# The experts' loops on TensorE: two nested hardware loops over expert and block written out as straight-line code

**Trace summary.** The page is one execution under the profiler, slowest core; times in us unless marked ns, Lnnn a source line. Parts: engine busy times, 40 slices in busy tenths (PEclk is TensorE's granted clock), DMA queues, the critical chain, the costliest instruction groups (busy, mean ns, idle before and its releaser), DMA issues.

```text
span 2857.9 us, 44532 instructions
## 1 busy us (share of the span) xinstructions
PE 2650.8 (93%) x14984; PEld 2305.6 (81%) x14984; DVE 1437.0 (50%) x2819; ACT 1153.2 (40%) x2829; POOL 835.2 (29%) x770
## 2 busy tenths in 40 slices
PE   6999999999996888888699999999999999999998
PEld 5888888888885777777588787887878878788787
DVE  5777877778765999999632121121221221112111
ACT  4666666666654555555342222222222222222222
POOL 2433333233316999999200000000280000000000
PEclk8999999999987999999799999999999999999999
DMA  6464655646443454444441111011230111001100
GB/s 136 76 103 87 98 96 88 106 79 98 86 68 93 120 146 128 138 136 126 156 143 59 60 59 54 7 59 60 80 121 22 60 60 59 30 31 59 60 15 15
DMA packets 129964, 234.02 MB, mean 82 GB/s; under 512 B 12312, under 2 KB 20792, under 8 KB 129824
## 3 DMA queue, kind: packets, MB, share of 16 engines
q1 hardware_dynamic: 125104, 223.12, 32.5%
q0 software_dynamic: 2560, 8.39, 0.9%
q10 hardware_dynamic: 2160, 0.53, 0.1%
HBM read 131.18 MB, written 50.50 MB: 64 GB/s over the span
## 4 chain that ended last, share of the span: by engine, by line
PE 49%; issue 1%; DMA 0%; DVE 0%; ACT 0%; SPq 0%; DVEq 0%; ACTq 0%
PE moe_bank L746 16%; PE moe_bank L745 16%; PE moe_bank L747 16%; DMA w_stage<-in_w 0%; DVE w_lo L1391 0%; SPq L1258 0%; SPq L1262 0%; DVE x_rows L1422 0%; ACT w_hi L1321 0%; DVE h_lo L1405 0%; SPq L1250 0%; ACT hid L1335 0%; ACT h_hi L1339 0%; DVE tile_sum L1354 0%; ACT w_hi L1322 0%
## 5 line engine op out<-in xcount | busy, mean ns | idle before, releaser
L1405 DVE TENSOR_TENSOR h_lo<-hid,h_hi 128x512 fp32r<-128x512 f32 x256 | 183.3, 716 | 1112.4 <-ACT h_hi L1339 1112.4
L1335 ACT ACTIVATE hid<-moe_bank,b_cols 128x512 f32<-128x512 f32 x256 | 176.7, 690 | 1058.2 <-PE moe_bank L747 1058.2
L746 PE MATMUL moe_bank<-z_lo,w_hi 128*128 128x512 f32 x1024 | 405.2, 396 | 14.7 <-issue 14.7
L745 PE MATMUL moe_bank<-z_hi,w_hi 128*128 128x512 f32 x1024 | 404.2, 395 | 9.0 <-issue 6.3
L747 PE MATMUL moe_bank<-z_hi,w_lo 128*128 128x512 f32 x1024 | 403.5, 394 | 0.0
L745 PE MATMUL moe_bank<-w_hi,h_hi 128*128 128x512 f32 x1024 | 398.5, 389 | 0.6 <-DVE h_lo L1405 0.6
L746 PE MATMUL moe_bank<-w_lo,h_hi 128*128 128x512 f32 x1024 | 398.3, 389 | 0.0
L747 PE MATMUL moe_bank<-w_hi,h_lo 128*128 128x512 f32 x1024 | 398.3, 389 | 0.0
L745 PE MATMUL conv_bank<-kv_hi,taps_hi 128*128 128x320 f32 (+1 forms) x640 | 202.9, 317 | 45.1 <-DVE terms L1015 21.8
L746 PEld LDWEIGHTS moe_bank<-z_lo,w_hi 128*128 128x128 f32 x1024 | 195.6, 191 | 57.8 <-issue 16.9
L745 PEld LDWEIGHTS moe_bank<-z_hi,w_hi 128*128 128x128 f32 x1024 | 195.4, 191 | 52.8 <-issue 12.1
(11 more groups left out here) (188 smaller groups left out, 5716.3 us busy)
## 6 DMA issues: line engine op xcount, KB each, us to landing
q_stack<-r_hi SPq DMA_DIRECT2D x64, 256.0 KB, 5.6
k_stack<-r_hi SPq DMA_DIRECT2D x64, 256.0 KB, 5.9
z_hi<-zT_d SPq DMA_DIRECT2D x16, 1024.0 KB, 7.6
z_lo<-zT_d SPq DMA_DIRECT2D x16, 1024.0 KB, 9.4
x_rows<-x_d SPq DMA_DIRECT2D x16, 1024.0 KB, 8.4
x_in<-in_x SPq DMA_DIRECT2D x16, 512.0 KB, 4.5
q_stack<-r_lo SPq DMA_DIRECT2D x32, 256.0 KB, 7.0
k_stack<-r_lo SPq DMA_DIRECT2D x32, 256.0 KB, 7.2
```

The lines of the kernel that those rows point to most:

```text
L745: pe.matmul(out, lhs[0], rhs[0], start=first, stop=False)
L746: pe.matmul(out, lhs[0], rhs[1], start=False, stop=False)
L1335: act.activation(hid[:, j % 2, :], h_bank[j % 4][:], ACT.Gelu_apprx_tanh, bias=b1_cols[:, e, j:j + 1]).then_inc(h_bank_free, 1)
L1405: dve.tensor_tensor(h_lo[:, j % 2, :], hid[:, j % 2, :], h_hi[:, j % 2, :].bitcast(F32), ALU.subtract).then_inc(h_low, 1)
```

**Starting point.**

| | us |
|---|---|
| median of three executions | 2866.52 (2862.31 to 2869.63) |
| the profiled execution, its own time | 2859.64 |
| its span, first to last instruction | 2857.9 |
| TensorE matmuls busy in the span | 2650.8 (93%) |
| VectorE, ScalarE, GpSimd busy | 1437.0, 1153.2, 835.2 |
| mean granted TensorE clock | 0.968 of full speed |

**Task.**

```python
router_logits = x @ gate_w.T                           # x: 4096 x 512, 8 experts
_, sel = jax.lax.top_k(router_logits.sum(axis=0), 2)   # two experts for all rows
rw = jax.nn.softmax(router_logits[:, sel], axis=1)
h = jax.nn.gelu(jnp.einsum('nd,kdf->knf', x, w1[sel]) + b1[sel][:, None, :])   # 512 -> 2048
y = jnp.einsum('knf,kfd->knd', h, w2[sel]) + b2[sel][:, None, :]               # 2048 -> 512
out = jnp.einsum('nk,knd->nd', rw, y)
```

**Modification.** The two `Fori` on TensorE become one Python loop over the same eight pairs, so that the 8 passes stand one after another in TensorE's stream. `it` is now a Python number, and so every wait compares with a constant. What is computed, the order of the matmuls, the tiles, the semaphores and the other engines' programs stay.

```diff
+import itertools
 from contextlib import ExitStack
...
             pe.wait_ge(b1_out, 1)
             pe.wait_ge(routed, 2)
 
-            with pe.Fori(0, 2) as e, pe.Fori(0, 4) as b:
+            for e, b in itertools.product(range(2), range(BLOCKS // 2)):
                 for parity in range(2):
-                    it = pe.snap(e * 8 + b * 2 + parity)
+                    it = e * BLOCKS + b * 2 + parity
 
                     def hidden(j):
                         if parity == 0:
```

**Forecast.** TensorE, with matmuls busy 93% of the span, was taken as the bound. Removing seven returns gave 37.0 us and all other terms nothing: 2866.5 - 37.0 = 2829.5 us, range 2820 to 2842.

**After the run.** New time over old: 0.9837, so faster.

The changed kernel takes **2820.53 us** (median of four executions, 2819.15 to 2823.82) against 2868.07 us for the kernel before beside it (2862.31 to 2872.57). The ratio is 0.9837, 95% interval 0.9817 to 0.9857: faster by 1.6%. The forecast was 2829.5 us, with a range from 2820 to 2842.

What follows compares the result with a forecast made beforehand.

Steps and rivals of the forecast that it cites:

- The loss at the returns: TensorE's seven loop returns in the experts: 37.0 us lost, 21.0 idle and 16.0 matmuls at slow clock, all removed.
- The cause: At each return of TensorE's experts loop, the body's head is fetched again on demand, which stops TensorE for about 3 us.
- rival C: Idle time belongs to waits at a pass's head, not the branch, and stays: 2865.5 us, chance 0.04.
- Register work and waits at nothing: Removing TensorE's register work and register-value waits inside experts passes gains nothing; upper bound 1 us in all.
- code in order at nothing: Eight experts bodies in TensorE's stream, fetched in order, cost nothing; upper bound 1 us.
- rival D: Straight-line code not fetched in time at the blocks' ends, stalling TensorE: 2942 us, chance 0.03.
- The other engines' returns at nothing: VectorE's and ScalarE's loop returns in the experts stay hidden behind their idle times of 3.27 and 6.80 us.
- rival B: VectorE's or ScalarE's returns now delay TensorE at output(0): 2839.5 us, at most 2855 with slow clock, chance 0.05.

Runs made afterwards that it cites:

- rounds_of_one: The changed kernel with each of the eight passes in a loop of one round, so no branch back is taken: 2823.68 us.
- pad_64: The kernel before, loops kept, with 64 increments of an unused semaphore ahead of them on TensorE: 2830.91 us, padding included.
- six_returns: The kernel before with the loop over the experts written out and the loop over the four pairs of blocks kept on TensorE: 2833.31 us.
- all_flat: The changed kernel with the loops of ScalarE and VectorE written out too: 2824.02 us.
- pad_256: The kernel before, loops kept, with 256 increments of an unused semaphore ahead of them on TensorE: 2900.37 us, padding included.
- small_loop: The kernel before, loops kept, without the third product of hidden(j), 640 matmuls a pass in place of 768: 2604.88 us, against 2605.32 written out straight.
- pad_224: The kernel before, loops kept, with 224 increments of an unused semaphore ahead of them on TensorE: 2864.60 us, padding included.
- idle_only: The changed kernel with a wait of TensorE for VectorE's last additions at the seven places, no branch: 2832.24 us.
- before_again: The kernel before measured once more, unchanged: 2867.21 us.

**Why the prediction was right, and where it missed.**

*The loss at the returns*, 37.0 us: measured 36.75 in the profiled pair. The term was read correctly as a whole, idle time and half clock together; idle time alone, 21.0 us, would have been little more than half of it.

*The cause.* That a fetch on demand stops TensorE was right: rounds_of_one takes branch, registers and waits away from the suspects (rival C), and pad_64 takes the fetch away and leaves the loop. The reason given for it was wrong: "the experts' body, of 768 and more register work, has its head fetched again" put it down to the body's size beside the attention's 712. The second loop of six_returns and pad_64 have the very same size and fetch nothing at their returns. It is the number of packets that the body touches, 8 against 7, and so its place. That the sequencer holds 8 and loses the head to the one fetched ahead is the theory that forecast the three padded kernels; no trace shows it directly. Nor is it the head alone that is fetched again, but the whole body, 9 packets a pass; only the first two cost time. On the predicted change this made no difference, since straight code has no return at all.

The Trainium skill, in Runtime: NRT & Kernel Launch, section Instruction fetch mechanics, has TensorE's instruction memory at 128 KiB, 2048 instructions, refilled in blocks of 16 KiB; eight packets agree with that. It also says that a taken branch to a target outside the current window of two pages forces a fetch; here bodies that touch 7 packets go round without one, and the measurement decides.

*Register work and waits at nothing, code in order at nothing* (rival D): 1380.00 of 1380.00 us busy, at 0.2267 us a step. Right.

*The other engines' returns at nothing* (rival B): 3.27 us of VectorE's wait as at the middle of a pass, and all_flat gains nothing. Right.

*The time*, 2829.5: the median is 9.0 us lower, 47.5 us below the kernel before instead of 37.0. The range, from 2820, holds it by 0.5 us only; its low end was drawn from the spread of the runs, and that it was just wide enough is luck. On the profiled executions' own scale the working came much nearer, 2822.6 us against 2820.54. The step that missed is the scale: "on the median's scale I forecast 2866.5 - 37.0" took the profiled execution's loss for that of the median one. The two profiles of the kernel before have 36.8 and 40.2 us of loss against the straight version, and pad_256, which lies alike in its packets, 41.2: the executions of the looped kernel differ by how long the gaps and the half clock are. The changed kernel has lost this spread, 1387.17 and 1387.10 us. The medians differ by 42.7 to 47.5 us. The remaining few us may stand ahead of the experts, where the code is the same; there the 25th matmul's start ranges from 1423.0 to 1430.6 us over the profiles without padding. That is not shown, as the executions of the medians have no profile, and why the looped kernel should have the later starts is open.

**What to carry to other kernels.**

Where an engine idles at each return of its loop and no other engine ends that idle time, look at the instruction queue: packets at the return mean that the body's head was fetched again, and what counts is how many packets the body touches, not its length; here moving it by a quarter of a packet did what eight written copies did. Price such a gap of TensorE with the matmuls behind it at half clock, where the granted clock falls there. Where a stall varies from execution to execution, forecast a median from more than one profile.

**What was not expected of the hardware.**

- TensorE's sequencer goes round a body that touches 7 packets of 16 KB without fetching anything (attention, small_loop, pad_64, the second loop of six_returns) and fetches at every return where it touches 8 (the kernel before, pad_224, pad_256, the first loop of six_returns).
- Where the first packet of such a body holds some 50 of its instructions instead of about 15, mostly one idle time of 1.1 us is left of two (7.9 us in seven returns of pad_224, and once 0.7 us more), and the clock stays at 1.00.
- The half clock does not follow every gap: none in idle_only (1.0 us), none in pad_224 (1.1 us), none at the three returns of six_returns (8.9 us of idle time in all), none at the second of before_again (3.1 us, and 1.00 from 1775 to 1793 us), but in the kernel before at a return with 2.6 us. What decides it is open. In the 18 us around the first return the kernel before has 0.91 (1595 to 1613 us), six_returns 1.00:

```profile
1592.00:1610.00 18.00, 15.16 (x66) 1.00 0.68 235
```
- An increment of a semaphore takes TensorE's sequencer about 0.15 us when many follow each other.
